# Graph attention with a Strassen-like product scheme: attends as four 64x64 tiles, products and edges reordered

## The chip, the cores and the metric

One core of a Trainium2 chip runs the whole program. The metric is the time of one execution on the device in microseconds (us), lower is better. TensorE multiplies, VectorE, ScalarE and GpSimd work on elements, SyncE issues all transfers here. The engines run side by side, each through its own list of instructions in order, and wait for each other by semaphores.

## What is computed

`x` has 128 graphs of 64 nodes with 1024 features each, `adj` a 64x64 adjacency matrix for each graph. Two nodes' graphs lie together in a row tile of 128 rows. Cut to what matters:

```python
output = einsum('bni,io->bno', feature, weight)
q = einsum('bni,io->bno', feature, wq)
k = einsum('bni,io->bno', feature, wk)
alpha = einsum('bno,bmo->bnm', q, k)
alpha = maximum(alpha, 0.0) * (graph != 0)
alpha = softmax(alpha, axis=1)
x = layernorm(x + einsum('bnm,bmo->bno', alpha, output), axis=-1)
```

## The kernel before

**Arithmetic.** Each float32 operand of a large product is split into a high part (ScalarE, rounding to the multiplier's format `fp32r`) and a low part (VectorE, the difference). Three passes, high x high, high x low, low x high (L311, L312, L313), give one product of 128 x 512. Large products of 1024 x 1024 are done by a scheme with seven products of half the size, P1 to P7, and sums of blocks in place of the eighth (B11, B12, B21, B22 are the blocks of `x`, T1 to T4 sums of them).

**Stages.** First M = wq wk^T is made from transposed weights (0 to 95 us). Then eight score stages, `s` = 0 to 7, take four pairs of row tiles each: ScalarE and VectorE make the operands `op`, GpSimd the sums `op_raw`, TensorE the products P1, P2, P6, P7, P4, P5, P3 into PSUM, and ScalarE and VectorE copy and add the blocks `y1`, `y2`, `y3`. `score_block` (L355) multiplies a block of these with a block of `x` into scores: float32 tiles of 128 rows x 64 columns, one for each of the two graphs of a row tile, each in two passes. VectorE and ScalarE make the softmax; SyncE stores it in `attn_d` in memory (`store_attn`). In the last score stage the weights for the values are loaded (`load_wv`), and their seven operands are made like M's (`wv_s1t` to `wv_s4`, `wv_hi`, `wv_lo`).

**Pair stage.** For each of 32 pairs `j` of row tiles, seven products of 12 matmuls each run in the order of `ORDER` (L25): P1, P2, P6, P5, P7, P4, P3. P1, P6, P7 and P4 accumulate in one bank, `psum[j % 2]`, and between them ScalarE copies the bank into `u[0]`, `u[1]`, `u[2]` and `v21`, of which `u` gets a second part from `psum[2]` or `psum[3]` by VectorE (`v_c11`, `v_c12`, `v_c22`). These are the four blocks C11, C12, C22 and C21 of the values: two row tiles (`a` = 0 holds C11 and C21, `a` = 1 holds C12 and C22 in the order of `attended`: number b belongs to row tile b // 2), two halves of columns. `attend` (L367) then multiplies each block with a 128x128 matrix `bd`, in which the attention of the two graphs of a row tile stands on the diagonal and zeros elsewhere, into bank 4 + b. C22, C21 and C12 of pair j - 1 stand after the second product of pair j, C11 of pair j after its fifth. VectorE adds the result to the row tile (`residual`) and takes statistics, GpSimd takes the root, ScalarE normalises a row tile of 1024 columns (`normalise`), SyncE stores it.

**Order of the work.** Nothing plans it: the order is what each engine's block of code writes out, and semaphores hold it. SyncE's queue (L194 to L304) issues loads and stores in one list, with waits between. In it `load_wv` (L264 to L268) stands behind the loop of the score stages and so behind `store_attn(6)` (L224). At the start of stage 0, VectorE (L692 to L701) makes the sums `m_s1t` and `m_s2`, and GpSimd (L890 to L893) `m_s4` and `m_s1`, each over 2048 columns. ScalarE's list for a pair is L603 to L648, VectorE's L831 to L873.

Of the kernel before, what the change touches and what calls it, by code (L numbers as in the profile page):

```python
# [4 lines left out]
P = 128  # L5
# [19 lines left out]
ORDER = [P1, P2, P6, P5, P7, P4, P3]  # L25
OP_B11, OP_B21, OP_T2, OP_T1, OP_T3, OP_T4, OP_B22 = range(7)
# [4 lines left out]
def graph_attention_resnorm(nc: bass.Bass, x, x_t, adj_t, w_v, wq_t, wk_t, out):  # L31
# [9 lines left out]
    with ctx:  # L41
# [20 lines left out]
        m_a12 = place("m_a12", [P, HALF, H], f32, 176 * KIB)  # L62
        m_a21 = place("m_a21", [P, HALF, H], f32, 184 * KIB)
        m_a22 = place("m_a22", [P, HALF, H], f32, 192 * KIB)
        m_a11 = place("m_a11", [P, HALF, H], f32, 200 * KIB)
# [17 lines left out]
        u = place("u", [P, 3, H], f32, 136 * KIB)  # L83
# [4 lines left out]
        bd = place("bd", [P, 2, 2, P], f32, 212 * KIB)  # L88
# [31 lines left out]
        m_s3, m_s1t, m_s2, m_s4, m_s1 = sem("m_s3"), sem("m_s1t"), sem("m_s2"), sem("m_s4"), sem("m_s1")  # L120
# [22 lines left out]
        bd_zeroed, half_set = sem("bd_zeroed"), sem("half_set")  # L143
        bd_loaded = [sem(f"bd_loaded{n}") for n in range(2)]
# [3 lines left out]
        rstd_ready, shift_ready, normed = sem("rstd_ready"), sem("shift_ready"), sem("normed")  # L148

# [16 lines left out]

        MC_AT = {P1: 1, P7: 2, P2: 3, P6: 4, P4: 5, P5: 6, P3: 7}
# [27 lines left out]
        def _(sp):  # L195
# [20 lines left out]
            sp.wait_ge(bd_zeroed, 1)  # L216
# [46 lines left out]
            sp.wait_ge(prod_done, products(s, P1, 3))  # L263
            load_wv(mc_raw[0][:, 1, :, :], 0, 0)  # L264
            load_wv(mc_raw[0][:, 0, :, :], 0, 1)
            sp.wait_ge(prod_done, products(s, P2, 3))
            load_wv(mc_raw[1][:, 1, :, :], 1, 0)
            load_wv(mc_raw[1][:, 0, :, :], 1, 1)  # L268
            sp.wait_ge(attn_stored, 16)
            load_bd(0)  # L270
# [7 lines left out]
            for j in range(PAIRS):  # L278
# [3 lines left out]
                if j == 0:  # L282
# [3 lines left out]
                    load_bd(1)  # L286
                else:
                    store_rows(j - 1, 0)
                    store_rows(j - 1, 1)
                    if j + 1 < PAIRS:  # L290
# [3 lines left out]
                        sp.wait_ge(attended[C11], j)  # L294
                        if j + 1 == 7 * TILES:
                            sp.wait_ge(attn_stored, 16 * SGS)
                        load_bd(j + 1)
            store_rows(PAIRS - 1, 0)
            store_rows(PAIRS - 1, 1)

            sp.wait_ge(attn_stored, 16 * SGS)
            for n in range(2):
                for a in range(2):
                    sp.wait_ge(rows_stored[n][a], 16 * PAIRS // 2)  # L304
# [3 lines left out]
        def _(pe):  # L308
# [52 lines left out]
            def attend(j, b):  # L361
                a, h = b // 2, j % 2
                pe.wait_ge(bd_loaded[h], 64 * (j // 2 + 1))
# [3 lines left out]
                nc.tensor.matmul(psum[:, 4 + b, :], bd[:, h, a, :], v, start=True, stop=True).then_inc(attended[b], 1)  # L367
# [68 lines left out]
            for j in range(PAIRS):  # L436
# [539 lines left out]
```

## Time and profile before

| | |
|---|---|
| Median of 3 runs | 1529.99 us (1529.34 to 1530.78) |
| Profiled execution | 1531.97 us |
| Its span | 1530.2 us |
| TensorE matmul busy | 1497.9 us (98%), 8064 instructions |
| VectorE busy | 853.3 us (56%) |
| ScalarE busy | 540.3 us (35%) |
| GpSimd busy | 412.4 us (27%) |
| Weight loads of TensorE busy | 1192.2 us (78%) |

The span is from the first to the last instruction on the chip; the profiled execution's own time has what lies around it as well. In the rows PE is TensorE, PEld its weight loads, DVE VectorE, ACT ScalarE, POOL GpSimd, SPq SyncE's queue. L311 is line 311 of the kernel. The engine's matmuls overlap, and their ends are modelled, so the distance between starts says what one costs.

### The profile page before, as it was taken

The numbers are of one execution on the slowest core, as the hardware profiler recorded it, in microseconds if no ns is written. First come the engines' busy times: TensorE is split into PE (matmuls) and PEld (weight loads), VectorE is DVE, ScalarE is ACT, GpSimd is POOL, SyncE is SP. The second block draws the span as 40 slices with busy tenths as digits, with TensorE's granted clock in tenths as the row PEclk, the third lists the DMA queues.
The fourth block names the chain that finished last, engine by engine and source line by source line (L and its number), as shares of the span: only waits on it lengthen the run. The fifth ranks groups of instructions, "written<-read, shape, count | busy, mean of one in ns | idle before, by whom it ended". The sixth has DMA issues, their size and how long they took to land.

```text
span 1530.2 us, 20328 instructions
## 1 busy us (share of the span) xinstructions
PE 1497.9 (98%) x8064; PEld 1192.2 (78%) x8064; DVE 853.3 (56%) x1258; ACT 540.3 (35%) x839; POOL 412.4 (27%) x300
## 2 busy tenths in 40 slices
PE   8979999999999999999899999999999999999997
PEld 7867888888888888888777777777777777777775
DVE  5247354545454453544687665665665665656564
ACT  5233233232323223232434334333333333433432
POOL 0133112130403031130652333233233233233320
PEclk9999999999999999999999999999999999999999
DMA  7010210212120211112422443443344344344332
GB/s 281 0 55 1 79 46 28 84 42 84 42 84 15 83 42 61 57 35 83 154 83 93 154 155 127 141 155 141 126 156 152 125 158 155 112 155 155 123 116 98
DMA packets 75806, 154.42 MB, mean 101 GB/s; under 512 B 17344, under 2 KB 19392, under 8 KB 75712
## 3 DMA queue, kind: packets, MB, share of 16 engines
q1 hardware_dynamic: 75712, 153.13, 29.0%
q8 instruction: 64, 1.05, 0.3%
q14 instruction: 30, 0.25, 0.0%
HBM read 117.44 MB, written 35.65 MB: 100 GB/s over the span
## 4 chain that ended last, share of the span: by engine, by line
PE 93%; DVE 4%; DMA 1%; issue 0%; ACT 0%; POOL 0%; SPq 0%; DVEq 0%
PE psum L311 28%; PE psum L313 27%; PE psum L312 27%; PE psum L367 7%; PE psum L355 4%; DVE op L654 1%; DVE mc L654 1%; DMA mc_raw<-w_v 1%; DVE mc_raw L657 0%; POOL mc_raw L879 0%; DVE wv_s L660 0%; DVE y L657 0%; DMA w_land<-wk_t 0%; DVE vop L654 0%; DVE t_raw L660 0%
## 5 line engine op out<-in xcount | busy, mean ns | idle before, releaser
L311 PE MATMUL psum<-op,mc 128*128 128x512 f32 x896 | 353.6, 395 | 15.4 <-DVE op L654 13.0
L311 PE MATMUL psum<-mc,vop 128*128 128x512 f32 x896 | 365.2, 408 | 0.0
L312 PE MATMUL psum<-op,mc 128*128 128x512 f32 x896 | 350.8, 392 | 0.0
L313 PE MATMUL psum<-op,mc 128*128 128x512 f32 x896 | 350.6, 391 | 0.0
L312 PE MATMUL psum<-mc,vop 128*128 128x512 f32 x896 | 348.9, 389 | 0.0
L313 PE MATMUL psum<-mc,vop 128*128 128x512 f32 x896 | 348.9, 389 | 0.0
L311 PEld LDWEIGHTS psum<-mc,vop 128*128 128x128 f32 x896 | 168.2, 188 | 61.4 <-ACT u L474 21.0
L882 POOL TENSOR_TENSOR op_raw<-xr 128x512 f32<-128x512 f32 x64 | 96.0, 1534 | 442.0 <-PE psum L313 442.0
L311 PEld LDWEIGHTS psum<-op,mc 128*128 128x128 f32 x896 | 169.5, 189 | 52.8 <-DVE op L654 13.9
L312 PEld LDWEIGHTS psum<-mc,vop 128*128 128x128 f32 x896 | 168.3, 188 | 40.2 <-issue 7.4
L313 PEld LDWEIGHTS psum<-op,mc 128*128 128x128 f32 x896 | 169.4, 189 | 35.5
L312 PEld LDWEIGHTS psum<-op,mc 128*128 128x128 f32 x896 | 169.5, 189 | 34.8
L313 PEld LDWEIGHTS psum<-mc,vop 128*128 128x128 f32 x896 | 168.2, 188 | 35.7
L654 DVE TENSOR_TENSOR op<-op_raw,op 128x512 fp32r<-128x512 f32 x96 | 119.2, 1244 | 105.7 <-ACT op L474 99.0
L882 POOL TENSOR_TENSOR tp<-xp 128x512 f32<-128x512 f32 x64 | 84.8, 1324 | 295.6 <-DVE vop L654 293.7
L474 ACT ACTIVATE u<-psum 128x512 f32<-128x512 f32 x96 | 57.4, 598 | 280.4 <-PE psum L313 275.5
L654 DVE TENSOR_TENSOR vop<-tp,vop 128x512 fp32r<-128x512 f32 x128 | 87.6, 686 | 112.5 <-ACT vop L474 112.5
L657 DVE TENSOR_TENSOR y<-psum,y 128x512 f32<-128x512 f32 x96 | 65.8, 689 | 148.0 <-PE psum L313 148.0
L654 DVE TENSOR_TENSOR vop<-xp,vop 128x512 fp32r<-128x512 f32 x96 | 96.1, 1001 | 60.5 <-ACT vop L474 58.6
L474 ACT ACTIVATE y<-psum 128x512 f32<-128x512 f32 x128 | 73.6, 594 | 141.3 <-PE psum L313 138.4
L657 DVE TENSOR_TENSOR u<-psum,u 128x512 f32<-128x512 f32 x96 | 66.4, 692 | 90.3 <-ACT u L474 65.1
L474 ACT ACTIVATE op<-op_raw 128x512 fp32r<-128x512 f32 x96 | 60.7, 632 | 151.1 <-POOL op_raw L882 151.1
(75 smaller groups left out, 1580.7 us busy)
## 6 DMA issues: line engine op xcount, KB each, us to landing
xr<-x_t SPq DMA_DIRECT2D x128, 256.0 KB, 4.2
xp<-x_t SPq DMA_DIRECT2D x128, 256.0 KB, 3.3
rows<-x SPq DMA_DIRECT2D x64, 512.0 KB, 4.6
out<-rows SPq DMA_DIRECT2D x64, 512.0 KB, 2.6
w_land<-wq_t SPq DMA_DIRECT2D x16, 256.0 KB, 8.0
w_land<-wk_t SPq DMA_DIRECT2D x16, 256.0 KB, 6.1
mc_raw<-w_v SPq DMA_DIRECT2D x4, 1024.0 KB, 9.7
adj_int<-adj_t SPq DMA_DIRECT2D x16, 128.0 KB, 2.1
```

The costliest lines, as they stand in the source:

```text
L311: nc.tensor.matmul(dst, left[0], right[0], start=first, stop=False, skip_group_check=chain)
L312: nc.tensor.matmul(dst, left[0], right[1], start=False, stop=False, skip_group_check=chain)
L313: return nc.tensor.matmul(dst, left[1], right[0], start=False, stop=last, skip_group_check=chain)
L355: done = nc.tensor.matmul(score_sum[g, t0 + t, :], xr[:, b, t, o * P + g.start:o * P + g.stop], y[:, o, r], start=(first and o == 0 and t ...
L367: nc.tensor.matmul(psum[:, 4 + b, :], bd[:, h, a, :], v, start=True, stop=True).then_inc(attended[b], 1)
L474: return nc.scalar.activation(dst, src, ACT.Copy)
L654: return nc.vector.tensor_tensor(dst, src, hi.bitcast(f32), ALU.subtract)
L657: return nc.vector.tensor_tensor(dst, a, b, ALU.add)
L882: return nc.gpsimd.tensor_tensor(dst, a, b, ALU.subtract)
```

## The change

The large products stay as they are. What changes:

- **Attends.** `bd` with its zeros goes. `at` holds the two 64x64 matrices of a row tile one above the other, and each attend is two matmuls of 64 rows x 64 columns, one for each graph. For the second row tile of a pair, the graphs are exchanged: its two `x` blocks (B22, B12) are loaded with the halves of their 128 rows swapped, its attention matrices too, and its tiles write the other half of PSUM's partitions, which puts the rows back. So C11 and C21 use the quadrants on the diagonal of the array, C12 and C22 the other two. All four attends of pair j - 1 stand together after the third product of pair j; in the last pair C11 and C22 stand before the last product.
- **Order of the products** in a pair: P7 before P5. `u` is doubled.
- **First edge.** GpSimd's two large sums at the start of stage 0 go to VectorE or are made in another place; the order of VectorE's work there is new.
- **Second edge.** `load_wv` stands ahead of `store_attn(6)`.
- **Tail.** The last row tile's normalisation and store are done in two halves, on ScalarE and VectorE.

The diff, cut to its core:

```diff
-ORDER = [P1, P2, P6, P5, P7, P4, P3]
-OP_B11, OP_B21, OP_T2, OP_T1, OP_T3, OP_T4, OP_B22 = range(7)
+ORDER = [P1, P2, P6, P7, P5, P4, P3]
+OP_B11, OP_B21, OP_T2, OP_T3, OP_T1, OP_T4, OP_B22 = range(7)
...
-        u = place("u", [P, 3, H], f32, 136 * KIB)
+        us = [place("u0", [P, 3, H], f32, 136 * KIB), place("u1", [P, 3, H], f32, 186 * KIB)]
...
-        bd = place("bd", [P, 2, 2, P], f32, 212 * KIB)
+        at = place("at", [P, 2, 2, NODES], f32, 212 * KIB)
...
                     land(s, B12)
+                    if s == SGS - 1:
+                        sp.wait_ge(prod_done, products(s, P1, 3))
+                        load_wv(mc_raw[0][:, 1, :, :], 0, 0)
+                        load_wv(mc_raw[0][:, 0, :, :], 0, 1)
+                        sp.wait_ge(prod_done, products(s, P2, 3))
+                        load_wv(mc_raw[1][:, 1, :, :], 1, 0)
+                        load_wv(mc_raw[1][:, 0, :, :], 1, 1)
                     store_attn(s - 1)
...
             def load_xp(j):
                 for b in range(4):
-                    sp.dma_start(xp[:, j % 2, b, :], x_block(j // TILES, j % TILES, b)).then_inc(xp_landed[j % 2], 16)
+                    block = x_block(j // TILES, j % TILES, b)
+                    if b in (B11, B21):
+                        sp.dma_start(xp[:, j % 2, b, :], block).then_inc(xp_landed[j % 2], 16)
+                    else:
+                        there = xp[:, j % 2, b, :].rearrange("p (c r) -> p c r", c=HALF)
+                        block = block.rearrange("p (c r) -> p c r", c=HALF)
+                        for g in range(2):
+                            sp.dma_start(there[:, :, GRAPHS[g]], block[:, :, GRAPHS[1 - g]])\
+                              .then_inc(xp_landed[j % 2], 16)
...
-            def load_bd(j):
+            def load_at(j):
                 s, t = j // TILES, j % TILES
-                for a in range(2):
-                    for g in GRAPHS:
-                        sp.dma_start(bd[g, j % 2, a, g], attn_d[s, g, t + 4 * a, :]).then_inc(bd_loaded[j % 2], 16)
+                sp.dma_start(at[:, j % 2, 0, :], attn_d[s, :, t, :]).then_inc(at_loaded[j % 2], 16)
+                for g in range(2):
+                    sp.dma_start(at[GRAPHS[g], j % 2, 1, :], attn_d[s, GRAPHS[1 - g], t + 4, :])\
+                      .then_inc(at_loaded[j % 2], 16)
...
-                nc.tensor.matmul(psum[:, 4 + b, :], bd[:, h, a, :], v, start=True, stop=True).then_inc(attended[b], 1)
+                for g in range(2):
+                    last = nc.tensor.matmul(psum[GRAPHS[1 - g if a else g], 4 + b, :], at[GRAPHS[g], j % 2, a, :],
+                                            v[GRAPHS[g], :], start=True, stop=True)
+                last.then_inc(attended[b], 1)
...
                 pair_product(j, 1, psum[:, 2, :], True)
+                pe.wait_ge(p1s_copied, j + 1)
+                pair_product(j, 2, chain, False)
                 if j > 0:
...
+                    attend(j - 1, C11)
                     attend(j - 1, C22)
                     attend(j - 1, C21)
                     attend(j - 1, C12)
-                pe.wait_ge(p1s_copied, j + 1)
-                pair_product(j, 2, chain, False)
+                pe.wait_ge(u2s_copied, j + 1)
+                pair_product(j, 3, chain, False)
                 wait(pe, v_c12, j)
-                pair_product(j, 3, psum[:, 3, :], True)
-                pe.wait_ge(u2s_copied, j + 1)
-                pair_product(j, 4, chain, False)
-                attend(j, C11)
+                pair_product(j, 4, psum[:, 3, :], True)
                 pe.wait_ge(u3s_copied, j + 1)
                 pair_product(j, 5, chain, False)
                 pe.wait_ge(v_c22, j + 1)
+                if j == PAIRS - 1:
+                    attend(j, C11)
+                    attend(j, C22)
                 pair_product(j, 6, psum[:, 3, :], False)
-            attend(PAIRS - 1, C22)
             attend(PAIRS - 1, C21)
             attend(PAIRS - 1, C12)
...
             dve.wait_ge(m_copied, 16)
-            add(mc_raw[P6][:, 1, :, :], m_a21[:, :, :], m_a22[:, :, :]).then_inc(m_s1t, 1)
-            dve.wait_ge(m_s1t, 1)
-            dve.wait_ge(mc_lo, 2)
-            sub(m_a11[:, :, :], mc_raw[P6][:, 1, :, :], m_a11[:, :, :]).then_inc(m_s2, 1)
+            add(mc_raw[P5][:, 1, :, :], m_a21[:, :, :], m_a22[:, :, :]).then_inc(m_s1, 1)
             m_lo(P2, m_a12[:, :, :])
             block_lo(0, P2, B21)
+            dve.wait_ge(m_s1, 1)
+            dve.wait_ge(mc_lo, MC_AT[P7])
+            sub(m_a11[:, :, :], mc_raw[P5][:, 1, :, :], m_a11[:, :, :]).then_inc(m_s2, 1)
             dve.wait_ge(m_s2, 1)
-            m_lo(P6, m_a11[:, :, :])
-            m_lo(P4, m_a22[:, :, :])
+            sub(mc_raw[P3][:, 1, :, :], m_a12[:, :, :], m_a11[:, :, :]).then_inc(m_s4, 1)
...
+                if s == 0:
+                    first_block(0)
+                    m_lo(P6, m_a11[:, :, :])
+                for t in range(TILES):
+                    operand_lo(s, P6, t, t2_raw[:, t, :])
+                for o in range(0 if s > 0 else 1, 4):
+                    first_block(o)
+                if s == 0:
+                    m_lo(P4, m_a22[:, :, :])
...
+                if 0 < j < PAIRS:
+                    residual(j - 1, C11)
+                if more:
+                    pair_lo(j + 1, OP_T2)
+                if 0 < j < PAIRS:
+                    residual(j - 1, C22)
                 if j > 0:
                     residual(j - 1, C21)
-                    variance(j - 1, 0, 4 * j - 2 if j > 1 else 2)
-                    residual(j - 1, C22)
+                    variance(j - 1, 0, 4 * j - 1)
                     residual(j - 1, C12)
                     shift_rows(j - 1, 0)
...
+                if j == PAIRS - 1:
+                    residual(j, C11)
+                    residual(j, C22)
+                if j == PAIRS:
+                    r = rows[1][:, 1, :H]
+                    nc.vector.tensor_scalar(r, r, mean_var[:, 1, 1, 0:1], rstd[:, 1, 1:2], ALU.subtract, ALU.mult)\
+                        .then_inc(half_normed, 1)
...
-            pool.wait_ge(m_s2, 1)
-            sub(mc_raw[P3][:, 1, :, :], m_a12[:, :, :], m_a11[:, :, :]).then_inc(m_s4, 1)
-            add(mc_raw[P5][:, 1, :, :], m_a21[:, :, :], m_a22[:, :, :]).then_inc(m_s1, 1)
```

## Rows read from the trace of the kernel before

**Rows 1.** The page's chain that ended last, shares of the span by engine:

```profile
PE 93%; DVE 4%; DMA 1%; issue 0%; ACT 0%; POOL 0%; SPq 0%; DVEq 0%
```

**Rows 2.** The chain in order of time, one period of the pair stage (start, us, what):

```profile
833.07 0.86 PE psum L367 x2
...
844.93 2.57 PE psum L367 x6
...
855.69 0.86 PE psum L367 x2
```

**Rows 3.** Groups by line, the attends (shapes, count, busy us, mean ns, idle before):

```profile
L367 PE MATMUL psum<-u,bd 128*128 128x512 f32 x192 | 97.9, 591 | 0.0
...
L367 PE MATMUL psum<-v,bd 128*128 128x512 f32 x64 | 32.7, 592 | 0.0
```

**Rows 4.** Busy time in a window: PE, PEld, DVE, ACT, POOL, PEclk, DMA share, GB/s:

```profile
844.50:867.10 22.60, 22.60 (x93) 17.18 (x93) 13.71 (x24) 8.70 (x13) 7.32 (x7) 1.00 0.39 141
```

**Rows 5.** Timeline of TensorE, the four places where it stood still (in brackets):

```profile
114.21 0.80 PE L311 MATMUL psum<-op,mc 128*128 128x512 f32 x1 [7.77 <-DVE op L654]
...
126.44 0.50 PE L311 MATMUL psum<-op,mc 128*128 128x512 f32 x1 [2.42 <-DVE y L657]
...
764.42 0.80 PE L311 MATMUL psum<-op,mc 128*128 128x512 f32 x1 [5.26 <-DVE op L654]
...
797.25 2.08 PE L355 MATMUL psum<-y,xr 128*64 128x64 f32 x64 [1.77 <-DVE y L657]
```

**Rows 6.** Busy time in the windows at half clock behind the first two:

```profile
114.20:117.10 2.90, 2.89 (x7) 2.32 (x8) 2.90 (x2) 0.00 (x0) 0.00 (x0) 0.50 0.00 0
127.40:130.80 3.40, 3.40 (x10) 2.62 (x9) 0.18 (x1) 0.00 (x0) 0.00 (x0) 0.50 0.02 5
```

**Rows 7.** Timeline of TensorE around a lone attend:

```profile
832.91 1.02 PE L367 MATMUL psum<-u,bd 128*128 128x512 f32 x2
...
834.09 0.40 PE L312 MATMUL psum<-mc,vop 128*128 128x512 f32 x1
```

**Rows 8.** Timeline of TensorE, two score blocks and the products around one:

```profile
179.46 3.95 PE L355 MATMUL psum<-y,xr 128*64 128x64 f32 x128
...
194.13 0.39 PE L313 MATMUL psum<-op,mc 128*128 128x512 f32 x1
194.44 2.08 PE L355 MATMUL psum<-y,xr 128*64 128x64 f32 x64
...
196.79 0.39 PE L312 MATMUL psum<-op,mc 128*128 128x512 f32 x1
```

**Rows 9.** Timeline of TensorE, the window from 797.25 to 797.30 us alone:

```profile
797.25 0.28 PE L355 MATMUL psum<-y,xr 128*64 128x64 f32 x2 [1.77 <-DVE y L657]
```

**Rows 10.** Timeline of ScalarE, the second copy of pair 0:

```profile
806.30 0.58 ACT L474 ACTIVATE u<-psum 128x512 f32<-128x512 f32 x1
```

**Rows 11.** Timelines of VectorE and GpSimd at the start of stage 0:

```profile
98.56 2.29 DVE L660 TENSOR_TENSOR m_a<-mc_raw,m_a 128x2048 f32<-128x2048 f32 x1
...
102.97 11.19 DVE L654 TENSOR_TENSOR op<-xr,op 128x512 fp32r<-128x512 f32 x4
...
100.93 6.57 POOL L882 TENSOR_TENSOR mc_raw<-m_a,m_a 128x2048 f32<-128x2048 f32 x1 [43.45 <-DVE m_a L660]
```

**Rows 12.** The chain in order of time, last score stage:

```profile
737.72 13.85 DMA mc_raw<-w_v
```

**Rows 13.** Timelines of GpSimd and VectorE, last score stage:

```profile
755.41 6.60 POOL L882 TENSOR_TENSOR mc_raw<-mc_raw 128x2048 f32<-128x2048 f32 x1
...
768.90 4.48 DVE L654 TENSOR_TENSOR mc<-mc_raw,mc 128x2048 fp32r<-128x2048 f32 x2
```

**Rows 14.** Timelines of TensorE and VectorE, behind the last product:

```profile
1517.93 1.02 PE L367 MATMUL psum<-u,bd 128*128 128x512 f32 x2
...
1519.91 0.69 DVE L657 TENSOR_TENSOR rows<-psum,rows 128x512 f32<-128x512 f32 x1 [1.09 <-PE psum L367]
```

More of the change, by code:

```diff
@@ L142, in graph_attention_resnorm @@
         added = [sem(f"added{b}") for b in range(4)]
-        bd_zeroed, half_set = sem("bd_zeroed"), sem("half_set")
-        bd_loaded = [sem(f"bd_loaded{n}") for n in range(2)]
+        half_set = sem("half_set")
+        at_loaded = [sem(f"at_loaded{n}") for n in range(2)]
         rows_loaded = [[sem(f"rows_loaded{n}_{a}") for a in range(2)] for n in range(2)]
@@ L285, in _ @@
                     load_rows(1)
-                    load_bd(1)
+                    load_at(1)
                 else:
@@ L293, in _ @@
                         load_rows(j + 1)
-                        sp.wait_ge(attended[C11], j)
+                        sp.wait_ge(attended[C21], j)
+                        sp.wait_ge(attended[C12], j)
                         if j + 1 == 7 * TILES:
                             sp.wait_ge(attn_stored, 16 * SGS)
-                        load_bd(j + 1)
+                        load_at(j + 1)
             store_rows(PAIRS - 1, 0)
-            store_rows(PAIRS - 1, 1)
+            g, t = row_tile(PAIRS - 1, 1)
+            sp.wait_ge(half_normed, 1)
+            sp.dma_start(out[g, t, :, :H], rows[1][:, 1, :H]).then_inc(rows_stored[1][1], 16)
+            sp.wait_ge(normed, 2 * PAIRS)
+            sp.dma_start(out[g, t, :, H:], rows[1][:, 1, H:]).then_inc(rows_stored[1][1], 16)
             sp.wait_ge(attn_stored, 16 * SGS)
@@ L605, in _ @@
                 here = j < PAIRS
+                u = us[j % 2]
                 if here:
@@ L611, in _ @@
                     else:
-                        act.wait_ge(attended[C11], j)
+                        wait(act, attended[C11], j - 1)
                     copy(u[:, 0, :], psum[:, j % 2, :]).then_inc(p1s_copied, 1)
@@ L624, in _ @@
                     act.wait_ge(pair_done, 7 * j + 3)
-                    if j > 0:
-                        act.wait_ge(attended[C12], j)
+                    wait(act, attended[C12], j - 1)
                     copy(u[:, 1, :], psum[:, j % 2, :]).then_inc(u2s_copied, 1)
@@ L629, in _ @@
                     pair_hi(j + 1, OP_T2)
+                if here:
+                    act.wait_ge(pair_done, 7 * j + 4)
+                    wait(act, attended[C22], j - 1)
+                    copy(u[:, 2, :], psum[:, j % 2, :]).then_inc(u3s_copied, 1)
+                if more:
+                    pair_hi(j + 1, OP_T3)
                 if j > 0:
@@ L633, in _ @@
                     pair_hi(j + 1, OP_T1)
-                if here:
-                    act.wait_ge(pair_done, 7 * j + 5)
-                    if j > 0:
-                        act.wait_ge(attended[C22], j)
-                    copy(u[:, 2, :], psum[:, j % 2, :]).then_inc(u3s_copied, 1)
-                if more:
-                    pair_hi(j + 1, OP_T3)
-                if j > 0:
-                    normalise(j - 1, 1)
+                if 0 < j < PAIRS:
+                    normalise(j - 1, 1)
+                elif j == PAIRS:
+                    act.wait_ge(shift_ready, 2 * PAIRS)
+                    r = rows[1][:, 1, H:]
+                    nc.scalar.activation(r, r, ACT.Identity, bias=shift[:, 1, 1:2], scale=rstd[:, 1, 1:2])\
+                        .then_inc(normed, 1)
                 if here:
@@ L748, in _, with first_block @@
                     add(t2_raw[:, t, :], t2_raw[:, t, :], xr[:, B11, t, :]).then_inc(t2_done, 1)
-                for t in range(TILES):
-                    operand_lo(s, P6, t, t2_raw[:, t, :])
-                for o in range(4):
+                def first_block(o):
                     dve.wait_ge(prod_done, products(s, P2, o))
@@ L868, in _ @@
                 if here:
-                    residual(j, C11)
+                    dve.wait_ge(pair_done, 7 * j + 5)
+                    dve.wait_ge(u3s_copied, j + 1)
+                    add(u[:, 2, :], psum[:, 3, :], u[:, 2, :]).then_inc(v_c22, 1)
                 if j > 0:
```

64 lines of the change are left out of this document (26 added, 38 removed).

## The prediction

> **What bounds the kernel now.** I read four views. First the chain of work that ended last: TensorE holds 93% of it [rows 1], so time goes only where TensorE's own work shrinks, or where it waits. Then the same chain in order of time through the pair stage: from one lone attend to the next it is 855.69 - 833.07 = 22.62 us, and each pair holds one attend of two passes (0.86 us) and three in a row of six passes (2.57 us) [rows 2]. By line, the attends are 192 passes from `u` and 64 more from `v21`, 128 x 512 each [rows 3]: 32 pairs x 4 attends x 2 passes, 0.43 us each. No engine beside TensorE is near its limit in that stage: of a window of 22.60 us VectorE is busy 13.71, ScalarE 8.70, GpSimd 7.32, the DMA engines 0.39, at full clock [rows 4]. Last the edges: TensorE stands still four times, for 7.77 and 2.42 us at the start of the first score stage, 5.26 us in the last one and 1.77 us at the start of the pair stage [rows 5]; with the first two went 2.9 and 3.4 us of running at a granted clock of 0.50, 1.2 in place of 2.4 GHz [rows 6].
>
> **The attends.** A lone attend costs more than its two passes: from its start to the second matmul after it are 834.09 - 832.91 = 1.18 us, less one product matmul (0.23) 0.95 us [rows 7]. So the attends of a pair take 0.95 + 2.57 = 3.52 us, and the 84 product matmuls (22.62 - 3.52)/84 = 0.2274 us each. The change leaves the 84 alone and makes 4 attends into 8 tiles of 64x64 with two passes each, 16 passes, still 512 columns wide, so 0.43 us each. What counts is how many run side by side. No row shows a tile that takes half the rows of the array. The nearest are the score blocks: tiles of 128 rows x 64 columns, two passes each, two column halves in turn. A block of 128 such passes takes 3.95 us, one of 64 takes 2.08 [rows 8]: 1.87 us for 64, 29 ns each, where 64 columns of a full-array pass would take 0.43 x 64/512 = 54 ns. So two tiles run side by side. From both sides: all four quadrants together would give 16/4 = 4 steps of 0.43 (1.72 us), nothing together 16 steps (6.88 us). I take 4 steps: C11 and C22 use four different quadrants, as do C21 and C12, and what waits stand between them (`v_c22`, `v_c12`, `added`) are met some 8 us before, since the group now stands after the third product.
>
> Is a second tile let past the first one's unfinished passes? In the code's order both passes of one tile stand ahead of the next tile's first. Where a score block starts with TensorE idle, two passes start within the first 0.05 us [rows 9]; the second can't be the same tile's second pass, which would have to follow the first's 54 ns. So tiles overtake here. The Trainium skill, "TensorE: Matmul & The Clock Gate", Part 3 on packing small matmuls, says otherwise: matmuls start and end strictly in the order of the program. By the rows a group has 4 steps; by that rule it has 9, and the sum would end near 1537 instead of 1469. I go by the rows and keep the rule as a rival.
>
> **The price of changing the tile shape.** Around the block of 64, from the last product matmul before it (194.13) to the second after it (196.79) are 2.66 us; less two product matmuls (0.45) and the block's 1.87, 0.34 us remain [rows 8]. The lone and triple attends of full width pay no such price, the new groups do, once per pair. After: 1.72 + 0.34 = 2.06 us per group against 3.52: **1.46 us less in each of 31 pairs, 45.3 us**. In the last pair C11 and C22 stand before the last product: 2 x 0.43 + 0.34 = 1.20 against 0.95, 0.25 back. Sum 45.0. Bounds of the shape price: nothing (10.5 us more gain) to twice (10.5 less).
>
> **Order of the products.** P1, P6, P7, P4 share one accumulator, and ScalarE copies it out between them. Before, P5 stood between P6 and P7; now the attends do (2.06 us), and P5 stands between P7 and P4 (2.73 us). A copy takes 0.6 us [rows 10] and needs some 0.9 from the matmul's end: covered in both places, and free because `u` is doubled, so that it needn't wait for the attends of the pair before. If this cover failed, its 0.9 us would stand on the path 31 times. It fails once, at j = 0, where no attends stand between P6 and P7: there ScalarE's copy of the second block starts at 806.30 behind the softmax [rows 10], 7.0 us after the score block's end near 799.3, and ends at 7.6; the two products before take 5.5. **2.1 us lost**, once. Before, P5 covered it. VectorE has to add `psum[3]` into C22 before the seventh product. Behind the attends it first does four residuals (8 operations of about 0.69 us [rows 14] = 5.5), two operand splits and the small ones (2.2): 7.7 us from 9.4 us into the pair, so free at 17.1; its sum is done at 17.8, TensorE wants it at 8.2 + 2.06 + 8.2 = 18.4. It holds by 0.6 us: the thinnest place in the change. What lateness beyond that there is would count 31 times.
>
> **Transfers.** Each pair issues two of its four block loads as two halves of 256-byte pieces, two issues more, and three attention loads instead of four. SyncE's queue now issues six transfers where it had four before the stores of the pair before; nothing waits for these loads for most of a pair, and the DMA engines are at 0.39 [rows 4]. I cost it at nothing; were they late, GpSimd's sums and with them product three would be.
>
> **First edge.** The 7.77 us come from VectorE: its four operand pieces for P2 take 11.19 us while GpSimd does two sums of 2048 columns, the first 6.57 us [rows 11]; alone VectorE does 2048 columns in 2.29 [rows 11]. The change takes both sums off GpSimd and gives one of them to VectorE after those pieces. VectorE then: sum 98.5, split of P2 100.8, pieces 103.2, before P1 ends at 106.3. No gap. What is late next: two sums (107.8), T2 for four tiles in two sums (112.7), the first C11 block 113.4 (TensorE's fourth product of P2 wants it at 114.4), split of P6 115.7, pieces 118.1, where P2 ends at 117.2: 1 us stays. GpSimd has nothing to do there, so its queue loses two waits. Gain: 7.77 + 2.42 + half of 2.9 + half of 3.4 [rows 5, 6] = 13.3, less 1: **12.3 us**; from 9 (another gap of 2 with a drop of the clock) to 13.
>
> **Second edge.** The value weights are issued behind `store_attn(6)` in SyncE's queue; the last landing starts at 737.72 and takes 13.85 us [rows 12]. Now they are issued ahead of it, after P1 and P2 of the last score stage, over 10 us sooner, and the store behind them still waits for its softmax. The 5.26 us gap goes. But the pair stage starts when a longer chain ends: GpSimd's sum to 762.01, ScalarE's splits, VectorE's two splits ending at 773.38 [rows 13], then GpSimd, ScalarE and VectorE by turns to the score block at 797.25 [rows 5]. Only VectorE's lateness leaves it: 762.0 + 2 + 4.5 = 768.5 or a bit more instead of 773.38, 4 us, so that most of TensorE's gain turns into a wait of some 4 us before that score block, perhaps at half clock for a while (0.5). Less the 2.1 of j = 0: **1.5 us**, from -2 to 5.
>
> **Tail.** From the end of the last product, 1517.93, to VectorE's first residual, 1519.91, are 1.98 us [rows 14]. Now C21 goes first and C12 beside it: 1.25. One residual less stands behind it (1.4 us), the last normalisation is shared by two engines (0.6), and the last store goes in halves; its landing now queues behind the store ahead. I take **2.5 us**, from 1 to 4.
>
> **Sum.** 45.0 + 12.3 + 1.5 + 2.5 = 61.3 us. The profiled execution took 1531.97 us with a span of 1530.2, 2.0 above the median of 1529.99: 1470.7 by its own clock, 1468.7 for a median. I say **1469**. Its own range: 1457 (no shape price) to 1482 (one step more per group, 31 x 0.43 = 13).
>
> **Rivals.** (1) *Two at a time.* Each attend's two tiles take different rows and write the same PSUM bank; if such tiles exclude each other, two of the four run at any time: 8 steps, 8 x 0.43 + 0.34 = 3.78 against 3.52, 8 us lost in 31 pairs and 1.5 in the last, against 16.3 from the edges: **1523**. For it: the score blocks show only two together. Against: the two tiles of a score block write one bank at the same time, though from the same rows. The Trainium skill, "TensorEngine Tiling (Array Packing)", Gotcha 1 on PSUM pressure, states that exclusion; no run here shows it yet.
> (2) *Program order* (slower). Each tile's first pass runs beside the second pass of the tile ahead, no more: 9 steps, 9 x 0.43 + 0.34 = 4.21, 0.69 x 31 = 21.4 lost, 2 in the last pair and tail, 16.3 gained: **1537**. It decides from 9 steps on; at 8 the edges still win. Against it: [rows 9].
> (3) *No overlap between row halves and shapes at all*: 16 steps, 7.22 us, 3.70 x 31 + 4.5 lost: **1633**.
> (4) *VectorE late*: the 0.6 us is used up by contention such as rows 11 show, and up to one sum (0.69) is missing per pair: 1469 + 21 = **1490**.
>
> **Numbers.** Four steps 0.70, VectorE late or a step more (1475 to 1492) 0.12, two at a time 0.09, program order 0.05, no overlap 0.03, something unseen 0.01. The range 1457 to 1492 takes in the first two, 0.82. Differences under 0.2% (3 us) can't be told from none. Faster: 0.70 + 0.12 + 0.09 = 0.91; slower 0.08; same 0.01.
>
> **What would show it.** A period of 21.2 us in the chain, with one group of 16 passes in about 2.1 us; 3.8, 4.2 or 7.2 us name rivals 1 to 3. A wait of TensorE on VectorE's `u` before the seventh product would be rival 4. P2 of the first stage should start at 106.3 without a gap, the score block of the pair stage near 781 (797.25 - 12.3 - 4), with some 4 us of idleness before it. I'm wrong if the period is unchanged.

## The result, and the profile after

The changed kernel takes **1470.57 us** (median of 4 runs, 1470.12 to 1471.11) against 1529.66 of the kernel before (4 runs, 1529.29 to 1530.78): a ratio of 0.9613, 95% interval 0.9596 to 0.9629. The profiled execution took 1470.15 us with a span of 1468.4. The forecast was 1469, in a range of 1457 to 1492. In the table of the experiments one run of the kernel with the old first edge, of 3597.05 us, is left out of that kernel's median.

The page of the changed kernel, busy time by engine, then the chain that ended last by engine:

```profile
PE 1446.8 (99%) x8320; PEld 1157.2 (79%) x8320; DVE 845.4 (58%) x1260; ACT 534.2 (36%) x839; POOL 395.5 (27%) x297
...
PE 46%; DVE 0%; ACT 0%; issue 0%; DVEq 0%
```

The 46% stands beside the 93% of [rows 1], but this chain is followed back only to 787.11 us; from there on nearly all of it is TensorE. In order of time it shows the new period, 21.14 us where [rows 2] have 22.62 (start, us, what):

```profile
830.92 1.88 PE psum L388 x16
...
852.06 1.88 PE psum L388 x16
```

The attends by line, which answer to [rows 3]: 512 passes of 64x64 in place of 256 of full width.

```profile
L388 PE MATMUL psum<-u,at 64*64 64x512 f32 x384 | 62.5, 606 | 0.0
...
L388 PE MATMUL psum<-v,at 64*64 64x512 f32 x128 | 32.8, 590 | 0.0
```

TensorE's timeline around one group (start and length in us, engine, line, operation, tiles, shapes, count, idle time before it and its releaser in brackets), and first the window from 830.80 to 831.00 us of it alone:

```profile
830.85 0.66 PE L388 MATMUL psum<-u,at 64*64 64x512 f32 x4
```

```profile
830.85 1.09 PE L388 MATMUL psum<-u,at 64*64 64x512 f32 x8
831.76 0.60 PE L388 MATMUL psum<-v,at 64*64 64x512 f32 x2
831.77 0.60 PE L388 MATMUL psum<-u,at 64*64 64x512 f32 x2
832.18 0.60 PE L388 MATMUL psum<-v,at 64*64 64x512 f32 x2
...
832.72 0.50 PE L328 MATMUL psum<-mc,vop 128*128 128x512 f32 x1
```

Four passes start together, then steps of some 0.43 us: four steps, as forecast. The busy window (PE, PEld, DVE, ACT, POOL, clock, DMA share, GB/s) stands beside [rows 4]; TensorE is still the only engine near its limit:

```profile
844.50:865.64 21.14, 21.14 (x102) 16.20 (x101) 13.66 (x25) 8.52 (x14) 7.06 (x7) 1.00 0.46 152
```

**First edge.** VectorE's and TensorE's timelines at the start of stage 0. The four pieces that took 11.19 us [rows 11] take 2.49; of the two gaps of 7.77 and 2.42 us [rows 5] one of 0.64 is left, before P6:

```profile
94.16 0.39 PE L328 MATMUL psum<-op,mc 128*128 128x512 f32 x1
...
99.40 2.49 DVE L678 TENSOR_TENSOR op<-xr,op 128x512 fp32r<-128x512 f32 x4
...
116.72 0.50 PE L328 MATMUL psum<-op,mc 128*128 128x512 f32 x1 [0.64 <-DVE op L678]
...
119.67 2.08 PE L372 MATMUL psum<-y,xr 128*64 128x64 f32 x64
```

The score block of the last line starts 25.51 us after P1; before it was 38.30 (95.40 to 133.70). So this edge gave 12.79 us.

**Second edge.** Timelines of TensorE, VectorE and GpSimd in the last score stage and the first pair, then the busy window at half clock:

```profile
741.07 5.05 POOL L924 TENSOR_TENSOR mc_raw<-mc_raw 128x2048 f32<-128x2048 f32 x1
...
741.80 4.87 DVE L678 TENSOR_TENSOR op<-op_raw,op 128x512 fp32r<-128x512 f32 x1
...
746.72 0.50 PE L328 MATMUL psum<-op,mc 128*128 128x512 f32 x1 [1.60 <-DVE op L678]
...
762.35 8.02 DVE L678 TENSOR_TENSOR mc<-mc_raw,mc 128x2048 fp32r<-128x2048 f32 x2 [3.72 <-ACT mc L499]
...
778.20 1.28 DVE L681 TENSOR_TENSOR y<-psum,y 128x512 f32<-128x512 f32 x2
...
779.53 3.25 PE L372 MATMUL psum<-y,xr 128*64 128x64 f32 x64 [3.93 <-DVE y L681]
...
790.44 0.50 PE L328 MATMUL psum<-mc,vop 128*128 128x512 f32 x1 [1.62 <-ACT u L499]
```

```profile
780.09:783.50 3.41, 3.41 (x56) 3.20 (x51) 1.19 (x2) 0.61 (x2) 2.60 (x2) 0.50 0.26 91
```

P5's gap is 1.60 us instead of 5.26, the pair stage's score block waits 3.93 instead of 1.77 and then runs for the most part at a granted clock of 0.50, and the seven products of j = 0 have a new wait of 1.62.

**Tail.** Timelines of all engines, and beside them [rows 14]:

```profile
1457.83 0.39 PE L330 MATMUL psum<-mc,vop 128*128 128x512 f32 x1
...
1458.15 1.08 PE L388 MATMUL psum<-v,at 64*64 64x512 f32 x4
...
1459.05 1.07 PE L388 MATMUL psum<-u,at 64*64 64x512 f32 x4
...
1459.34 0.69 DVE L681 TENSOR_TENSOR rows<-psum,rows 128x512 f32<-128x512 f32 x1 [0.39 <-PE psum L388]
...
1463.83 0.81 ACT L665 ACTIVATE rows<-rows,shift,rstd 128x512 f32<-128x512 f32 x1
```

**Where the 61.8 us of span went** (1530.2 - 1468.4). TensorE's first product of stage 0 starts at 95.40 before and 94.16 after; that 1.24 us is not the change's (see the last section). From the first product to the last matmul of the last product it is 1422.30 and 1363.67 us, 58.63 less; from that matmul to the end 12.48 and 10.54, 1.94 less. In what follows the stretch between the first and the last of these matmuls is called the *middle*: it leaves the start out and is read from one profile of each kernel. The kernels with one run have no interval; what is read from them below is far above 3 us or comes from the profile.

### The profile page after: what moved, and what is told of

Same layout as the page of the kernel before. It is cut to its first block and busy times, and to the rows that moved or that the text cites. A ratio compares the mean times of both kernels' runs of the same rounds, so it can differ in the third digit from the quotient of the medians.

```text
span 1468.4 us, 20896 instructions
## 1 busy us (share of the span) xinstructions
PE 1446.8 (99%) x8320; PEld 1157.2 (79%) x8320; DVE 845.4 (58%) x1260; ACT 534.2 (36%) x839; POOL 395.5 (27%) x297
## 5 line engine op out<-in xcount | busy, mean ns | idle before, releaser
L328 PE MATMUL psum<-mc,vop 128*128 128x512 f32 x896 | 352.8, 394 | 1.6 <-ACT u L499 1.6
L329 PE MATMUL psum<-mc,vop 128*128 128x512 f32 x896 | 349.1, 390 | 0.0
L330 PE MATMUL psum<-mc,vop 128*128 128x512 f32 x896 | 348.5, 389 | 0.0
L678 DVE TENSOR_TENSOR vop<-xp,vop 128x512 fp32r<-128x512 f32 x96 | 99.4, 1037 | 76.3 <-ACT vop L499 75.2
L975 POOL TENSOR_TENSOR rstd<-var_eps,minus_half 128x1 f32<-128x1 f32 x64 | 46.7, 730 | 346.1 <-DVE var_eps L855 346.1
L681 DVE TENSOR_TENSOR rows<-psum,rows 128x512 f32<-128x512 f32 x128 | 87.7, 685 | 78.3 <-PE psum L388 78.3
```

The costliest lines, as they stand in the source:

```text
L328: nc.tensor.matmul(dst, left[0], right[0], start=first, stop=False, skip_group_check=chain)
L329: nc.tensor.matmul(dst, left[0], right[1], start=False, stop=False, skip_group_check=chain)
L330: return nc.tensor.matmul(dst, left[1], right[0], start=False, stop=last, skip_group_check=chain)
L678: return nc.vector.tensor_tensor(dst, src, hi.bitcast(f32), ALU.subtract)
L681: return nc.vector.tensor_tensor(dst, a, b, ALU.add)
L975: nc.gpsimd.tensor_tensor(rstd[:, j % 2, a:a + 1], var_eps[:, j % 2, a:a + 1], minus_half[:, :], ALU.pow)\
```

## The experiments

| Kernel | Median, us | Ratio to before (95%) | Middle, us |
|---|---|---|---|
| before | 1529.66 | | 1422.30 |
| changed | 1470.57 | 0.9613 (0.9596 to 0.9629) | 1363.67 |
| changed, once more | 1470.72 | 0.9611 (0.9597 to 0.9626) | 1363.69 |
| no exchange of graphs | 1525.4, one run | | 1418.65 |
| attends in another order | 1470.98, one run | | 1364.13 |
| attends at full width | 1513.17, one run | | 1405.91 |
| one sum more on VectorE | 1470.6, one run | | 1363.18 |
| two sums more on VectorE | 1484.88, one run | | 1377.73 |
| old first edge | 1482.4, three runs | 0.969 (0.9674 to 0.9707) | 1374.88 |
| weights loaded late | 1474.2 | 0.9633 (0.9617 to 0.9649) | 1366.11 |
| old tail | 1472.58 | 0.9623 (0.9607 to 0.964) | 1363.73 |
| C12's sums earlier | 1467.3 | 0.959 (0.9576 to 0.9604) | 1359.25 |
| the same and ScalarE's order | 1465.98 | 0.9578 (0.9564 to 0.9592) | 1358.27 |
| the same and one sum moved | 1466.03 | 0.958 (0.9566 to 0.9595) | 1358.63 |

**Do the quadrants make the four steps?** Both row tiles of a pair use the diagonal quadrants; loads and waits go back to what that needs.

```diff
-                    last = nc.tensor.matmul(psum[GRAPHS[1 - g if a else g], 4 + b, :], at[GRAPHS[g], j % 2, a, :],
+                    last = nc.tensor.matmul(psum[GRAPHS[g], 4 + b, :], at[GRAPHS[g], j % 2, a, :],
```

> The changed kernel, but the graphs of the second row tile are not exchanged: all four attends use the two quadrants on the diagonal. Same number of passes, same result. Theory (the quadrants decide): an attend's two tiles run together, but the next attend has to wait for the same quadrants, so a group takes 8 steps of 0.43 in place of 4: 1.72 us more per pair, a period of 22.86 us in place of 21.14, and 1470.6 + 31 x 1.72 + 1 = 1525 us. Rival (half-sized tiles are cheap by themselves, or any four of them overlap since they write different banks): the period stays at 21.1 and the time at 1471.

The chain of this kernel in order of time has a period of 22.89 us:

```profile
832.88 3.58 PE psum L378 x16
855.77 3.58 PE psum L378 x16
```

That is 1.75 us more than with the exchange, 4 steps of 0.437: eight steps. So the exchange of graphs makes the gain; the small tiles on two quadrants alone leave 4 us of 59, and those come from the edges.

**Can a tile overtake blocked ones?** C21, which needs the quadrants that C11 holds, stands ahead of C22, whose quadrants are free.

```diff
                     attend(j - 1, C11)
-                    attend(j - 1, C22)
                     attend(j - 1, C21)
+                    attend(j - 1, C22)
                     attend(j - 1, C12)
```

> The changed kernel with the attends of a group in the order C11, C21, C22, C12: two attends on the same quadrants now stand next to each other, so that C22's first tiles have to overtake six passes that are blocked. Theory (each quadrant takes its own next pass, however far behind it stands): still 4 steps, period 21.14, 1471 us. Rival (TensorE looks past a few blocked passes only, as far as the two or three that the changed kernel needs): about 6 steps, 0.86 us more per pair, 1471 + 27 = 1498 us.

The period is 21.154 us. TensorE's timeline of one group, all of it and then the window 831.24 to 831.30 alone:

```profile
831.27 1.10 PE L388 MATMUL psum<-u,at 64*64 64x512 f32 x8
832.17 0.59 PE L388 MATMUL psum<-v,at 64*64 64x512 f32 x2
```

```profile
831.27 0.67 PE L388 MATMUL psum<-u,at 64*64 64x512 f32 x4
```

Four passes that read `u` start together, and eight run before the first that reads `v21` (C21): two tiles of C11 and two of C22, which had C11's two second passes and C21's four ahead of them. The order of the code costs 0.014 us per pair.

**Full width at the group's new place.** The attends as 128x128 with `bd` again, which GpSimd fills with zeros, and the loads as that needs; the place and the order as changed.

```diff
-                for g in range(2):
-                    last = nc.tensor.matmul(psum[GRAPHS[1 - g if a else g], 4 + b, :], at[GRAPHS[g], j % 2, a, :],
-                                            v[GRAPHS[g], :], start=True, stop=True)
-                last.then_inc(attended[b], 1)
+                nc.tensor.matmul(psum[:, 4 + b, :], bd[:, j % 2, a, :], v, start=True, stop=True).then_inc(attended[b], 1)
```

> The changed kernel with attends of full width again (128x128 with zeros, two passes each), in the new place and order. Theory: 8 passes of 0.43 and no price for a change of tile shape: period 84 x 0.2274 + 3.44 = 22.54 us, 1470.6 + 31 x 1.40 = 1514 us; so 0.34 us per pair less than with tiles on the diagonal alone, which is what a change of tile shape costs. Rival (the price belongs to each switch between the products and float32 attends, whatever their shape): 22.86 us, as with the tiles on the diagonal, 1525 us.

```profile
833.17 3.43 PE psum L379 x8
855.66 3.43 PE psum L379 x8
```

The chain's period is 22.49 us: eight steps of 3.43 in all, the rest (22.487 - 3.43)/84 = 0.2269 us for each product matmul. The kernel without the exchange has eight steps too, of another shape, and takes 22.887: the change of shape costs **0.40 us** per pair. Against the period before, 22.62, the four attends in one group save 0.13 even at full width.

**How much does VectorE have to spare?** One and two sums of 512 columns more in each pair, ahead of the sum into C22.

```diff
+                if 0 < j < PAIRS:
+                    if True:
+                        add(spare[:, :], score[:, :, :].rearrange("p t n -> p (t n)"),
+                            score[:, :, :].rearrange("p t n -> p (t n)"))
+                        add(edge[:, :, :], score[:, :, :], score[:, :, :])
```

(The kernel with one sum has no second `add`.)

> One extra VectorE sum (0.69 us as the other sums of a pair) in each pair's update. Theory, slack: VectorE's last sum of a pair lands 0.90 us before the 7th product wants it (trace of the changed kernel), so 0.69 us fit and the period stays 21.14 us: 1471 us, up to 1474 by the rows where the slack was less. Rival, VectorE is already what sets the period: each added sum costs its 0.69 us, x30 = 21 us: 1491 us. Two extra sums cost 0.50 us per pair, which by the theory is 1.38 - 0.90 = 0.48.

> The changed kernel with two more sums of 128 x 512 per pair on VectorE, into tiles that nobody reads, just ahead of the operand split that stands before its sum into C22. Theory (VectorE is 0.9 us ahead of TensorE there): 1.38 us are 0.5 too many, so TensorE waits some 0.5 to 0.6 us before each seventh product: 30 x 0.55 = 16 us, 1487 us. Rival (VectorE, busy for two thirds of the period, takes it in): 1471 us.

In the changed kernel VectorE's sum into C22 and the first matmul of the seventh product (timelines):

```profile
839.43 0.68 DVE L681 TENSOR_TENSOR u<-psum,u 128x512 f32<-128x512 f32 x1
...
841.01 0.39 PE L328 MATMUL psum<-mc,vop 128*128 128x512 f32 x1
```

The sum ends at 840.11, 0.90 us early. With one more the period stays 21.14, and the sum ends 0.3 us ahead of its user:

```profile
840.12 0.69 DVE L682 TENSOR_TENSOR u<-psum,u 128x512 f32<-128x512 f32 x1
...
841.11 0.39 PE L329 MATMUL psum<-mc,vop 128*128 128x512 f32 x1
```

(Its middle is 0.49 us shorter. With that go a stretch at a granted clock of 0.50 that began 1.6 us later, at 781.68, so that the pair stage's score block took 2.62 us instead of 3.25, and a wait at j = 0 of 1.26 us from start to start instead of 2.01.) With two more TensorE waits in 30 pairs; its waits (engine, line, waited for: us, times, longest):

```profile
PE psum L329 <- DVE u L682: 6.0, 30, 0.2
```

The period is 21.64. The list names 0.2 us of each, the period says 0.50: the list counts from the modelled end of the matmul ahead. By starts the wait is 0.36 us (841.16 to 841.75, less one matmul), and the matmul behind it comes another 0.11 late, 0.47 in all; 30 times that is 14.1 us, and the middle is 14.06 longer. One sum fits, the second is paid: rival 4 of the forecast exists, one sum away.

**The first edge alone undone.** Order of VectorE's and ScalarE's work, GpSimd's two sums and the buffers at the start of stage 0 as before.

```diff
+            pool.wait_ge(m_s2, 1)
+            sub(mc_raw[P3][:, 1, :, :], m_a12[:, :, :], m_a11[:, :, :]).then_inc(m_s4, 1)
+            add(mc_raw[P5][:, 1, :, :], m_a21[:, :, :], m_a22[:, :, :]).then_inc(m_s1, 1)
...
-            add(mc_raw[P5][:, 1, :, :], m_a21[:, :, :], m_a22[:, :, :]).then_inc(m_s1, 1)
+            add(mc_raw[P6][:, 1, :, :], m_a21[:, :, :], m_a22[:, :, :]).then_inc(m_s1t, 1)
```

> The changed kernel with the first edge as it was: GpSimd's two large sums, ScalarE's and VectorE's order at the start of stage 0. Theory (VectorE's four pieces for P2 are slow beside GpSimd's sums, and what follows on TensorE is shifted as a whole): the gaps of 7.8 and 2.4 us and the two stretches at half clock are back, 12 to 13 us more, 1483 us. Rival (later waits take most of it back, since the pair stage starts by VectorE's chain): under 6 us, at most 1477.

TensorE's and VectorE's timelines of this kernel:

```profile
113.98 0.80 PE L327 MATMUL psum<-op,mc 128*128 128x512 f32 x1 [7.77 <-DVE op L682]
126.21 0.50 PE L327 MATMUL psum<-op,mc 128*128 128x512 f32 x1 [1.00 <-DVE y L685]
...
102.73 11.19 DVE L682 TENSOR_TENSOR op<-xr,op 128x512 fp32r<-128x512 f32 x4
```

The old order brings the 11.19 us of VectorE's pieces and the gap of 7.77 back to the hundredth. It costs 11.8 us by the medians, 11.2 by the middle, where the whole edge gave 12.79: the second gap is 1.00 here where it was 2.42, and TensorE runs at a granted clock of 0.50 once, from 113.98 to 119.98, instead of twice [rows 6]. So this isn't wholly the old edge. The edit puts back GpSimd's sums and the orders together; that the sums alone make the pieces slow is not shown here.

**The weights' loads alone put back** behind the store of the attention.

```diff
-                    if s == SGS - 1:
-                        sp.wait_ge(prod_done, products(s, P1, 3))
-                        load_wv(mc_raw[0][:, 1, :, :], 0, 0)
...
             s = SGS - 1
+            sp.wait_ge(prod_done, products(s, P1, 3))
+            load_wv(mc_raw[0][:, 1, :, :], 0, 0)
```

> The changed kernel with the value weights' loads behind the store of the softmax again. Theory (the pair stage starts by the chain of VectorE, GpSimd and ScalarE, and only its first part gets later): some 4 us more, 1474 to 1475 us, and TensorE's gap before the score block of the pair stage gets smaller. Rival (TensorE's whole loss of 5.3 us and of clock is back): 8 us more, 1478 us. Rival (the loads are hidden either way): 1471.

```profile
751.81 0.79 PE L327 MATMUL psum<-op,mc 128*128 128x512 f32 x1 [5.27 <-DVE op L677]
784.63 2.08 PE L371 MATMUL psum<-y,xr 128*64 128x64 f32 x64 [2.13 <-DVE y L680]
```

In TensorE's timeline the gap of 5.27 us is back and the one before the score block is 1.8 smaller. By the middle the early loads are worth 2.44 us, by the medians 3.6, which hold up to 1.4 of the start.

**The tail alone undone:** C22 behind the last product, the last row tile normalised and stored whole.

```diff
                     attend(j, C11)
-                    attend(j, C22)
                 pair_product(j, 6, psum[:, 3, :], False)
+            attend(PAIRS - 1, C22)
             attend(PAIRS - 1, C21)
...
-            sp.wait_ge(half_normed, 1)
-            sp.dma_start(out[g, t, :, :H], rows[1][:, 1, :H]).then_inc(rows_stored[1][1], 16)
+            store_rows(PAIRS - 1, 1)
```

> The changed kernel with the old tail alone: the last attend behind the last product, the last row tile normalised and stored whole by ScalarE. Theory: the stretch from the last product's end to the end of the program goes from 10.25 back to 12.27 us, so 1472.5 us. Rival: the gain was elsewhere (another start-up phase of the clock), 1470.5 us as the changed kernel.

> The changed kernel once more, beside the next one on the same chip: 1470.5 us; between 1469 and 1472 as the length of the half-clock stretch at the start falls.

The end of its chain:

```profile
1464.39 2.44 ACT rows L599 x2
```

1.86 us by the medians on one chip, no more than the start alone can differ (see the last section). From the last product's last matmul to the end of the span it is 1470.07 - 1458.21 = 11.86 us against 10.54: 1.32 of the 1.94 are the new arrangement; the other 0.62 go with the smaller tiles behind the last product, which weren't undone alone, so that this share is argued and not shown.

**Past the changed kernel: the pair stage's start.** The score block waits for C12's last two sums (778.20 above), which stand in VectorE's list behind a split of the weights and two operand pieces. They go ahead of these:

```diff
             c12_last(1)
+            c12_last(2)
+            c12_last(3)
             dve.wait_ge(wv_s4, 1)
...
             pair_lo(0, OP_T3)
-            c12_last(2)
-            c12_last(3)
```

> The changed kernel with VectorE's last two sums of C12 ahead of the split of P2's weights (2.8 us) and of two operand splits at the start of the pair stage. Theory (TensorE's 4 us before that score block, and the stretch at half clock behind it, are only VectorE's order): the score block starts some 3.5 us sooner, and 1 us of clock comes back: 1466 us. Rival (the wait moves to the product behind the block, which needs the split): 1470 us.

The gain is 3.3 us by the medians and 4.42 by the middle. The block starts at 777.11 with no idle time before it and takes 2.08 us at full granted clock; the wait at j = 0 is longer, in TensorE's timeline:

```profile
787.47 0.50 PE L328 MATMUL psum<-mc,vop 128*128 128x512 f32 x1 [2.35 <-ACT u L499]
```

So in addition ScalarE's split of the weights goes ahead of the first copies of pair 0, and the exponential behind the second copy:

```diff
+                    if j == 0:
+                        act.wait_ge(prod_done, ALL)
+                        act.wait_ge(wv_s4, 1)
+                        split_hi(P3, wv_s2[:, :, :]).then_inc(wv_hi, 1)
                     act.wait_ge(pair_done, 7 * j + 1)
...
                     copy(u[:, 1, :], psum[:, j % 2, :]).then_inc(u2s_copied, 1)
+                if j == 0:
+                    softmax_exp()
```

> The same, and at pair 0 ScalarE makes the split of P3's weights before and the softmax's exponential after the second copy of the accumulator. Theory (TensorE's wait of 1.8 us before the fourth product of pair 0 is ScalarE's order alone): 1 to 1.5 us less than the kernel with C12 first, 1465 us. Rival (the copy waits for something else, or VectorE then waits for the exponential): no difference, 1466 us.

```profile
784.91 0.50 PE L328 MATMUL psum<-mc,vop 128*128 128x512 f32 x1 [0.69 <-ACT u L499]
793.83 0.50 PE L328 MATMUL psum<-mc,vop 128*128 128x512 f32 x1 [0.46 <-DVE u L681]
```

Of the wait at j = 0 there is 0.69 us left, and the seventh product of that pair has a new one of 0.46, for VectorE. **1465.98 us**, 4.6 below the changed kernel, 5.40 by the middle, and the intervals of the two ratios don't meet: the version that beats both. Last, GpSimd's subtraction, beside which VectorE's fourth piece took 4.87 us, is given to VectorE:

```diff
+                    dve.wait_ge(prod_done, products(s, P7, 3))
+                    sub(mc_raw[P7][:, 1, :, :], mc_raw[0][:, 1, :, :], mc_raw[0][:, 0, :, :]).then_inc(wv_s3, 1)
```

> The version with both edges mended, and GpSimd's sum of the value weights in the last score stage put on VectorE, which idles there. Theory: VectorE's fourth piece no longer runs beside GpSimd's subtraction, the 1.8 us gap before the fifth product at 746.7 goes, and the chain to the first pair stage is as much earlier: 1464.3 us. Rival: VectorE then gives its later pieces later by the sum it took over, and the gap only moves: 1466 us, as the version before it.

TensorE's and VectorE's timelines:

```profile
742.70 2.39 DVE L678 TENSOR_TENSOR op<-op_raw,op 128x512 fp32r<-128x512 f32 x2 [0.15 <-ACT op L499]
...
746.79 0.47 PE L328 MATMUL psum<-op,mc 128*128 128x512 f32 x1 [1.12 <-ACT y L499]
...
776.53 2.09 PE L372 MATMUL psum<-y,xr 128*64 128x64 f32 x64 [0.46 <-DVE y L681]
```

The pieces are quick now (2.39 us for the last two), but P5 still waits 1.12 us, for ScalarE's copy of `y`, and 0.46 come back at the score block: no gain, as the rival had it. VectorE's lateness was not the only thing that held P5: GpSimd's four operand sums ahead of it took 8.82 us beside the subtraction on VectorE (from 734.88), where they had taken 6.78 (from 734.33), and ScalarE's operand pieces and copies stand behind these sums.

## Why the prediction was right, and where its steps were off

- **Attends: right, and the term that carries the result.** Four steps, and a group costs 21.14 - 84 x 0.2269 = 2.08 us (2.06 forecast) where before it was 22.62 - 19.06 = 3.56 (3.52). 1.48 x 31 = 45.9; less the 0.25 of the last pair, which no run measured alone, 45.6 against 45.0.
- **Overtaking: right.** The start of four passes at 830.85, of four tiles with both passes of each tile written ahead of the next tile's first, already needs it; the kernel with the attends in another order shows it past six passes that could not start. The Trainium skill, "TensorE: Matmul & The Clock Gate", Part 3 on packing small matmuls, has matmuls start in the order of the program; these rows disagree, and rival 2 (1537) is out.
- **One bank from two row halves: right to doubt the rule.** C11's two tiles read different row halves and write one bank, in different partitions, and start together: the four passes at 830.85 all read `u`, and on the diagonal quadrants only C11's tiles do. The Trainium skill, "TensorEngine Tiling (Array Packing)", Gotcha 1 on PSUM pressure, excludes that; here it doesn't hold. What does make eight steps is the use of the same two quadrants by both row tiles (1525.4, where rival 1 gave 1523). Rival 3 falls with it.
- **Price of the shape: 0.34 forecast, 0.36 from the period (2.08 - 4 x 0.43), 0.40 from the pair of kernels with eight steps.** Taking it from the score blocks was sound.
- **Order of the products: right.** The copies stay covered in all pairs but j = 0. There 2.1 us were forecast and 1.78 came (2.01 between starts less one matmul); where the half clock ahead of it was taken away, it was 2.35 of idleness.
- **VectorE's slack: 0.6 forecast, 0.90 measured.** The operations were added at 0.69 us each, but in VectorE's timeline they start 0.59 to 0.73 us apart (832.77, 833.38, 833.97 and 834.69 are four such starts), and the list put at 7.7 us takes 7.39 (832.04 to 839.43). Too careful, with no effect on the time.
- **Transfers: nothing, as forecast.** TensorE's list of waits names no DMA and no GpSimd, with a DMA share of 0.46 instead of 0.39.
- **First edge: 12.3 forecast, 12.79 measured.** The one gap left stands where it was put, before P6.
- **Second edge: the step that was off in its parts; 1.5 forecast, about 0.2 measured.** "The 5.26 us gap goes" failed: 1.60 stayed. VectorE's fourth piece took 4.87 us beside a GpSimd subtraction, and ScalarE's copy stands right behind it, as the last kernel shows. The wait of "some 4 us" was right (3.93), and so was "near 781": 779.53, with the earlier start added 780.77. That point came 3.7 us sooner (17.72 less 12.79 and 1.24) where 4 were forecast. These 3.7 us are what the gap lost (5.26 - 1.60). Before, TensorE also ran for 4.70 us behind the gap at a granted clock of 0.50 (764.40 to 769.10), which the forecast did not list; half of that, the 2.35 us that came back with the full clock, went into the longer wait (3.93 - 1.77 = 2.16). But the half clock behind that wait cost half of its 3.41 us, 1.7 instead of the 0.5 put down. 3.7 - 1.7 - 1.8 = 0.2.
- **Tail: 2.5 forecast, 1.94 measured.** From the last product's last matmul to the first residual it is 1.51 us (1457.83 to 1459.34) against 2.21 (1517.70 to 1519.91), 0.70 of the 0.73 forecast, though C12 does not run beside C21 but 0.9 us later, because it waits for VectorE's sum with the last product. From that residual to the end of the last normalisation it is 5.30 us (to 1464.64) instead of 7.05 (to 1526.96), so 1.75 of the 2.0 expected; then the end of the span is 3.73 us behind it instead of 3.22, so 0.51 are lost with the last store where some 0.2 were allowed.
- **Sum.** 45.6 + 12.8 + 0.2 + 1.9 = 60.5, against 61.3 forecast and 58.63 + 1.94 = 60.57 measured. That the sum is closer than its parts is luck: 0.6 and 0.5 us too little for the attends and the first edge stand against 1.3 and 0.6 too much for the second edge and the tail. The medians differ by 59.1 since the profiled execution of before was 2.3 us above its median of these runs, and that of the changed kernel 0.4 below.

Left open: what the last pair alone lost, and whether the last store could be made to land earlier; neither was tried.

## What to carry to other kernels

An attention matrix that is half zeros is better cut into tiles of its blocks, but only if the tiles that stand together use different quadrants: here the exchange of two halves by the loads was worth the whole 1.75 us per pair, and without it the small tiles lose 0.27 to full width. An engine that is busy for 65% of the time (VectorE, 13.66 of 21.14 us) can still have only one operation to spare at the place that counts, so measure the slack by adding work. When an edge is mended, look for what is late next in the other engines' lists: here the order of VectorE's and ScalarE's work at the next edge was worth another 4.6 us.

## What the runs showed of the hardware that was not expected

**The start of the clock.** All kernels do the same work until the first score stage, and yet P1 starts between 94.15 and 95.64 us in their profiles. TensorE's timelines in the first 12 us, before and after:

```profile
10.84 0.63 PE L311 MATMUL psum<-wk_front,wq 128*128 128x512 f32 x1
11.27 0.43 PE L312 MATMUL psum<-wk_front,wq 128*128 128x512 f32 x1
```

```profile
8.23 0.60 PE L328 MATMUL psum<-wk_front,wq 128*128 128x512 f32 x1
8.65 0.42 PE L329 MATMUL psum<-wk_front,wq 128*128 128x512 f32 x1
```

The changed kernel's windows ahead of the step and behind it:

```profile
5.00:8.60 3.60, 3.10 (x7) 2.48 (x8) 2.62 (x5) 2.63 (x5) 0.00 (x0) 1.00 0.99 342
8.70:11.00 2.30, 2.30 (x12) 1.88 (x11) 1.89 (x4) 1.80 (x4) 0.00 (x0) 1.00 1.04 385
```

Matmuls stand 0.43 us apart at first, as they do at a granted clock of 0.50 (114.57 and 114.99 in the kernel with the old first edge), and 0.23 later, as at full clock. The windows print a granted clock of 1.00 on both sides, but the trace's first record of the clock starts only at the step, at 11.34 us before and 8.68 after: that the clock is the lower one ahead of it is read from the spacing alone. Before, six more matmuls run at the wide spacing, 6 x 0.20 = 1.2 us. Gains of 1 or 2 us can't be read from medians of a few runs here, hence the middle.

**VectorE beside GpSimd.** A VectorE piece of 512 columns took 0.62 us alone (2.49 for four) and 4.87 beside a GpSimd operation of 2048 columns; two weight splits took 4.48 alone [rows 13] and 8.02 beside GpSimd. With the GpSimd operation taken away the last two pieces took 2.39 where they had taken 6.42 (1.55 and 4.87, from 740.10 to 746.67). The other way round, GpSimd's four sums of 512 columns took 8.82 us instead of 6.78 when VectorE did the subtraction beside them.
